# A recurrent scan on one core: TensorE's loop written out, and one routed product per half

**Profiler page.** The page is one execution under the profiler, slowest core; times in us unless marked ns, Lnnn a source line. Parts: engine busy times, 40 slices in busy tenths (PEclk is TensorE's granted clock), DMA queues, the critical chain, the costliest instruction groups (busy, mean ns, idle before and its releaser), DMA issues. The chain is left out here.

```text
span 1873.7 us, 42952 instructions
## 1 busy us (share of the span) xinstructions
PE 1649.1 (88%) x13554; PEld 1083.3 (58%) x13554; DVE 1386.5 (74%) x2482; ACT 836.1 (45%) x1490; POOL 1209.7 (65%) x1123
## 2 busy tenths in 40 slices
PE   7999999469989989899899899899899999398774
PEld 5666666236656656556566566566566665265773
DVE  4556555459969979879789789799799998286654
ACT  2555545224434434434344344344344444265566
POOL 6544420148868868868778688688688887462430
PEclk9999999779989989989999899899899999699997
DMA  3233232354534644545445364355355551431007
GB/s 120 64 87 86 70 88 77 95 100 97 115 73 107 117 75 108 111 71 108 104 93 100 90 112 95 75 115 104 87 115 99 99 114 37 114 104 30 1 1 202
DMA packets 176567, 171.47 MB, mean 92 GB/s; under 512 B 61557, under 2 KB 160368, under 8 KB 166788
## 3 DMA queue, kind: packets, MB, share of 16 engines
q1 hardware_dynamic: 171124, 167.95, 40.7%
q0 software_dynamic: 5120, 1.05, 0.6%
q10 hardware_dynamic: 144, 0.01, 0.0%
HBM read 139.74 MB, written 44.02 MB: 98 GB/s over the span
## 5 line engine op out<-in xcount | busy, mean ns | idle before, releaser
L777 POOL TENSOR_TENSOR keep<-S,route 128x512 f32<-128x512 f32 x576 | 607.1, 1076 | 0.0
L773 POOL TENSOR_TENSOR decayed<-S,brep 128x512 f32<-128x512 f32 x288 | 374.5, 1300 | 253.3 <-DVE S L936 223.6
L866 PEld LDWEIGHTS ps<-delta,KV 16*128 16x128 f32 x4608 | 308.9, 189 | 320.6 <-DVE delta L924 173.6
L866 PE MATMUL ps<-delta,KV 16*128 16x128 f32 x4608 | 422.0, 301 | 76.8 <-issue 53.5
L930 DVE TENSOR_TENSOR ps<-ps,route 128x512 f32<-128x512 f32 x576 | 399.8, 694 | 93.9 <-ACT ps L802 85.2
L802 ACT ACTIVATE ps<-ps 128x512 f32<-128x512 f32 x288 | 167.6, 582 | 675.4 <-PE ps L866 675.4
L936 DVE TENSOR_TENSOR S<-ps,keep 128x1024 f32<-128x1024 f32 x288 | 352.6, 1224 | 26.0
L850 PE MATMUL ps<-KV,consts_sb 128*128 128x512 f32 x576 | 299.8, 602 | 17.1 <-DVE zero L961 17.1
L920 DVE TENSOR_TENSOR ps<-ps,S 128x512 f32<-128x512 f32 x288 | 202.6, 704 | 59.2 <-DVE S L936 48.6
L854 PE MATMUL ps<-zero 128*128 128x512 bf16 x576 | 224.4, 390 | 0.0
L278 POOL DMA_INDIRECT xcat<-emb_dram,rel_g x128 | 127.8, 999 | 120.8 <-DVE xcat L302 80.9
(11 more groups left out here) (174 smaller groups left out, 1669.2 us busy)
## 6 DMA issues: line engine op xcount, KB each, us to landing
brep<-beta_dram SPq DMA_DIRECT2D x288, 256.0 KB, 4.8
kvb_dram<-opb SPq DMA_DIRECT2D x144, 96.0 KB
route<-route_dram SPq DMA_DIRECT2D x72, 128.0 KB, 2.9
out_dram<-held SPq DMA_DIRECT2D x36, 256.0 KB, 3.1
keyT_dram<-kT SPq DMA_DIRECT2D x18, 256.0 KB, 2.4
beta_dram<-kvb_dram SPq DMA_DIRECT2D x18, 256.0 KB
KV<-kvb_dram SPq DMA_DIRECT2D x288, 16.0 KB
KV<-kvb_dram SPq DMA_DIRECT2D x36, 128.0 KB
```

The lines of the kernel that those rows point to most:

```text
L773: nc.gpsimd.tensor_tensor(decayed[:, X], S[:, at(1, X)], brep[:, (r // 2) % 2, r % 2, X * UNIT:(X + 1) * UNIT], ALU.mult).then_inc(decayed ...
L777: nc.gpsimd.tensor_tensor(grouped(keep[:, at(a, X)]), grouped(S[:, at(a, X)]), weight(r, 1, a, X), ALU.mult).then_inc(keep_ready, 1)
L866: mm = nc.tensor.matmul(ARG[a][X][:, u * P:(u + 1) * P], KV[32 * c:32 * c + 16, r // TG, r % TG, 2 * X + m, :], delta[32 * c:32 * c + 16, ...
```

**Old kernel.**

| what | before |
|---|---|
| median of 3 runs | 1878.46 us (1871.96 to 1882.34) |
| profiled execution: its time, its span | 1875.47 us, 1873.7 us |
| busy: TensorE matmul, weight load | 1649.1 us (88%), 1083.3 us (58%) |
| busy: VectorE, GpSimd, ScalarE | 1386.5 us (74%), 1209.7 us (65%), 836.1 us (45%) |
| mean granted TensorE clock | 0.949 of full speed |

**Computes.**

```python
def step(S, inp):
    logits_t, k_t, v_t, beta_t, q_t = inp
    _, idx = jax.lax.top_k(logits_t, TOP_K)
    mask = jnp.zeros_like(logits_t).at[rows, idx].set(1.0)
    sm = jax.nn.softmax(logits_t, axis=-1)
    uw = mask * sm
    uw = uw / (uw.sum(-1, keepdims=True) + 1e-08)
    kn = k_t / (jnp.linalg.norm(k_t, axis=-1, keepdims=True) + 1e-06)
    retrieved = jnp.einsum('bnij,bnj->bni', S, kn)
    delta = v_t - retrieved
    outer = delta[..., :, None] * kn[..., None, :]
    S_upd = jnp.tanh(beta_t[..., None] * S + outer)
    w = uw[..., None, None]
    S_new = (1.0 - w) * S + w * S_upd
```

**Patch.** The routing weights are transposed by a matmul with a permutation matrix (a fifth block of the constants) in place of the identity, so that their slots stand in the order of the state columns. One product on VectorE then covers the whole half, after the residual, and one on GpSimd covers the whole of what is kept. TensorE's loop over the bodies becomes a loop of the program that builds the kernel, so its nine bodies stand one behind the other.

```diff
@@ -103,8 +103,9 @@
         wout_sb, wout_in = sb(whole, "wout_sb", [P, D]), sem("wout_in")
 
         scan = whole.enter_context(ExitStack())
-        consts_sb, consts_in = sb(scan, "consts_sb", [P, 4, P]), sem("consts_in")
+        consts_sb, consts_in = sb(scan, "consts_sb", [P, 5, P]), sem("consts_in")
         spread_v, spread_b, mask = consts_sb[:, 0, :], [consts_sb[:, 1 + X, :] for X in range(2)], consts_sb[:, 3, :]
+        by_place = consts_sb[:, 4, :]
         KV = sb(scan, "KV", [P, 2, TG, XM, P])
         KT_COL = 2 * TG * SLOTS
         KT_AT = EARLY - 5 * NB * KT_COL
@@ -628,10 +629,11 @@
                 @block.tensor
                 def _(pe):
                     pe.wait_ge(route_ready, 1)
+                    pe.wait_ge(consts_in, 16)
                     for k in range(3):
-                        nc.tensor.transpose(
-                            ps[0:NB * CT, k, 0:P],
-                            rank[:, CT * k:CT * k + CT, :].rearrange("p t n -> p (t n)"), ident[:]).then_inc(route_ps, 1)
+                        nc.tensor.matmul(
+                            ps[0:NB * CT, k, 0:P], rank[:, CT * k:CT * k + CT, :].rearrange("p t n -> p (t n)"),
+                            by_place, start=True, stop=True).then_inc(route_ps, 1)
 
 
         with scan:
@@ -666,9 +668,9 @@
             def grouped(x):
                 return x.rearrange("p (s n i) -> p s n i", n=NB, i=NS)
 
-            def weight(r, h, a, X):
-                w = route[:, r // TG, (r % TG) // 2, :, r % 2, h, 8 * a + 4 * X:8 * a + 4 * X + 4]
-                return w.rearrange("p n s -> p s n").unsqueeze(3).to_broadcast([P, 4, NB, NS])
+            def weight(r, h, X):
+                w = route[:, r // TG, (r % TG) // 2, :, r % 2, h, 8 * X:8 * X + 8]
+                return w.rearrange("p n s -> p s n").unsqueeze(3).to_broadcast([P, 8, NB, NS])
 
             R = [ps[:, X, 0:2 * P] for X in range(2)]
             ARG = [[ps[:, 2 + X, :] for X in range(2)], [ps[:, 5 + 2 * X, :] for X in range(2)]]
@@ -773,9 +775,8 @@
                         nc.gpsimd.tensor_tensor(
                             decayed[:, X], S[:, at(1, X)],
                             brep[:, (r // 2) % 2, r % 2, X * UNIT:(X + 1) * UNIT], ALU.mult).then_inc(decayed_ready, 1)
-                        for a in (1, 0):
-                            nc.gpsimd.tensor_tensor(grouped(keep[:, at(a, X)]), grouped(S[:, at(a, X)]),
-                                                    weight(r, 1, a, X), ALU.mult).then_inc(keep_ready, 1)
+                        nc.gpsimd.tensor_tensor(grouped(keep[:, of_half(X)]), grouped(S[:, of_half(X)]),
+                                                weight(r, 1, X), ALU.mult).then_inc(keep_ready, 1)
 
                     def body(i):
                         for r in range(BODY):
@@ -906,9 +907,8 @@
                     retrieve(0, 0, 0)
                     open_arg(1, 0)
                     spread_beta(0, 0, 1)
-                    with pe.Fori(0, BODIES - 1) as i:
-                        body(i, False)
-                    body(BODIES - 1, True)
+                    for i in range(BODIES):
+                        body(i, i == BODIES - 1)
                     retrieve(T, 0, 1)
 
                 @block.vector
@@ -925,21 +925,20 @@
                             delta[:, 2 * X:2 * X + 2, r % TG, :], R[X].rearrange("p (m f) -> p m f", m=2),
                             mask.unsqueeze(1).to_broadcast([P, 2, P]), ALU.mult).then_inc(delta_ready, 1)
 
-                    def scaled(t, r, a, X):
-                        dve.wait_ge(tanh_ready, t * 4 + (2 * X + (1 if a else 2) + PRIMED))
-                        nc.vector.tensor_tensor(grouped(NEW[a][X]), grouped(NEW[a][X]), weight(r, 0, a, X),
+                    def scaled(t, r, X):
+                        dve.wait_ge(tanh_ready, t * 4 + (2 * X + 2 + PRIMED))
+                        nc.vector.tensor_tensor(grouped(new_half(X)), grouped(new_half(X)), weight(r, 0, X),
                                                 ALU.mult).then_inc(scaled_ready, 1)
 
                     def new_state(t, X):
-                        dve.wait_ge(scaled_ready, t * 4 + (2 * X + 2))
-                        dve.wait_ge(keep_ready, t * 4 + (2 * X + 2))
+                        dve.wait_ge(scaled_ready, t * 2 + (X + 1))
+                        dve.wait_ge(keep_ready, t * 2 + (X + 1))
                         nc.vector.tensor_tensor(S[:, of_half(X)], new_half(X), keep[:, of_half(X)],
                                                 ALU.add).then_inc(state_ready, 2)
 
                     def half(t, r, X, other, last):
-                        scaled(t, r, 1, X)
                         residual(other[0], r + (1 if X else 0), 1 - X)
-                        scaled(t, r, 0, X)
+                        scaled(t, r, X)
                         new_state(t, X)
                         if not last:
                             decay(other[0] + (1 - X), X)
@@ -1588,7 +1587,7 @@
     wb = A(L0_attn_W_beta).reshape(NB, NS, -1)
     proj = np.concatenate([kv[:, 0].reshape(NB * NS, -1), kv[:, 1].reshape(NB * NS, -1), wb.reshape(NB * NS, -1),
                            A(L0_attn_W_q), A(L0_attn_W_router)], 0).T
-    consts = np.zeros((128, 4, 128), np.float32)
+    consts = np.zeros((128, 5, 128), np.float32)
     for g in range(4):
         for k in range(4):
             consts[16 + 8 * (k % 2) + 2 * g + k // 2, 0, 32 * k + 4 * g:32 * k + 4 * g + 4] = 1.0
@@ -1596,6 +1595,9 @@
             consts[32 * k + 16 + g, 3] = 1.0
         for X in range(2):
             consts[32 * X + 48 + g, 1 + X, 32 * g:32 * g + 32] = 1.0
+    for b in range(128):
+        a, X = b // 8 % 2, b // 4 % 2
+        consts[b, 4, b // 16 * 16 + 8 * X + 4 * (a if X else 1 - a) + b % 4] = 1.0
     up = A(L0_ffn_up_w).transpose(2, 0, 1)
     arrays = {
         "patches": feat,
```

**Predicted.** TensorE was taken to set each half of the scan. 1878 us less 69 net for the turns, plus 3 for the products, gave about 1812; with smaller turns elsewhere it predicted 1806 us, 1784 to 1840 at 8 in 10.

**After the run.** The kernel now needs 4.3% less time.

The kernel before took 1879.99 us (median of 4 runs, 1871.96 to 1882.34) and the kernel after 1796.58 us (4 runs, 1795.58 to 1799.37). The ratio of the means is 0.9566, with a 95% interval of 0.9535 to 0.9597: 83 us faster by the medians, 78.5 us by the spans of the two profiled executions (1873.7 and 1795.2 us).

The account below looks back on a forecast made before the run.

Parts of the forecast that it names:

- The turn's price: TensorE's scan loop, jump back: about 11.5 us a turn, seven or eight turns, 80 to 92 us removed, all on the path.
- the net of 69 us: Scan loops: what the removal of TensorE's turns gains after 16 us is put back for the other engines' turns.
- The turns of the other engines: Scan loops of the other three engines, so far hidden under TensorE's: 2 us a turn, 16 us, put back.
- TensorE as the floor of a half: Scan in steady state: TensorE's back-to-back matmuls set a half's 3.86 us; VectorE, about 3.8 us, stands just below.
- The joined products: VectorE's routed products: two of 694 ns become one of 1224 ns, saving some 0.15 us a half, but TensorE floors it.
- the wait for the second tanh: Scan: the wide product must wait for ScalarE's second tanh; counted as plus 3 us.
- The chain behind the 3 us: Outer product, two tanh, product and sum, retrieval to next outer: about 7.75 us for two halves, level with 7.72.
- The way to slower: Eight-group products on VectorE or GpSimd run worse, 0.4 us a half, 115 us lost, about 1924 us; slower 0.05.
- The likeliest case of 1806 us: Whole kernel: 1806 us, with smaller turns elsewhere than the 2 us a turn put back in the sum of about 1812.

**Why the prediction was right, and which steps of it missed.**

The main cause of the outcome is that TensorE's loop was written out, so that TensorE no longer turns (jumps back to the start of its body of 16 steps). At each of its seven turns in the kernel before, TensorE stood without instructions (its matmuls idle for 5.38 and 2.20 us at one of them, while packets came over an instruction queue) and went on at a lowered clock (mean 0.72 over 18 us). That made the two halves there, taken together, 10.4 to 11.5 us longer than two others, 77.2 us in all; the span fell by 78.5 us. With the loop alone put back into the kernel after, it took 1868.6 us; with TensorE written out and the old products it took 1798.6 us, level with the whole change; and with three jumps in place of seven the scan was 32.3 us longer than with none.

- **The turn's price** was forecast as about 11.5 us, seven or eight times, 80 to 92 us, all of it on the path. It was seven times 11.0 us, 77.2 us. The mechanism held. The term was a little too large, since one turn near the upper end was taken for all, and since 85.2 us that VectorE waited for the tanh were used as the price (the net of 69 us is 85.2 less 16), though only 73.6 of them lie at the turns.
- **The turns of the other engines** were forecast to come out from under TensorE's and to give back 2 us each, 16 us in all. This step failed. With TensorE written out, VectorE, ScalarE and GpSimd still jump back, and the first tanh comes 3.87 us after the one before where the bodies meet; behind the start of the scan no distance is over 3.96 us. The term is zero. It had no row behind it, only bounds.
- **TensorE as the floor of a half** held. The distance from one half's first tanh to the next's was 3.869 us before and 3.870 us after, though the products were joined. With 0.43 us of TensorE's work taken from each half it fell to 3.70 us, and then VectorE had no wait for another engine and TensorE waited.
- **The joined products** were forecast to save VectorE 0.15 us a half, hidden under TensorE, and the wait for the second tanh to cost 3 us. The saving in busy time is there (two times 694 ns became one of 1232 ns), but little of it is a saving in the round, the time from one half to the next on VectorE: with TensorE's work cut, joined and split products differed by 0.025 us a half in the mean and by 0.05 in the median, in one run of each. The wait for the second tanh cost nothing either: the mean distance between the tanh grew by 0.001 us. The chain behind the 3 us was added up wrongly, as 1.50, 1.1, 2.5 and 2.4 us make 7.50 and not 7.75, so by its own terms it lay below the 7.72 us of two halves and not level with them.
- **The way to slower**, that products over eight groups run worse than two over four, did not come about: VectorE's is shorter, as above, and GpSimd was busy for 40 us less.

The likeliest case of 1806 us meant a gain of 72 us, and the medians gave 83. Part of the nearness is luck, as the errors ran against each other: 8 us too much on the turns (85.2 against 77.2), and 16 and 3 us given back that never were.

The Trainium skill, on its page "Runtime: NRT & Kernel Launch", section "Instruction fetch mechanics", says that instructions are fetched ahead in sequence and that a taken branch to a place outside what is held must wait for a DMA. The trace agrees with it for TensorE: idle with no other releaser behind each jump, and 24 more packets on an instruction queue with seven turns than with none (121 against 97). A body holds some 2,425 matmuls and weight loads on TensorE (21,822 in nine bodies); VectorE has 159 counted instructions in a body before and 127 after, and only TensorE's jump cost time. Whether the length of the body is what tells the two apart was not tried.

**What to carry to other kernels.**

Look for a loop's turn before tuning its body: find one instruction that ticks once a round, list the distances between its starts, and price the few that stand out. Write out the loop of the engine that stands still there; a loop of several bodies a pass takes its share of the gain. On an engine near its limit, price a join of two instructions by the distances between starts and not by durations, and ask first which engine sets the round.

**What the runs showed of the hardware.**

- A jump back cost TensorE more than its idle time. The matmuls behind it ran at a lowered clock (the mean over 18 us was 0.72, and two matmuls of 512 columns took 1.91 us instead of 1.02), so that the half behind the late one was late again, by 1.2 to 2.5 us.
- Jumps that brought a packet of instructions fewer were cheaper. With the loop put back into the kernel after, five jumps began with one packet of 16 KB and cost 9.3 to 9.7 us, and two began with two packets and cost 11.6 and 12.2 us. All seven of the kernel before began with two and cost 10.4 to 11.5 us.
- The same drop of the clock came without a jump: in one execution of the kernel before with only TensorE written out, TensorE waited 3.42 us for ScalarE at the start of the scan; behind that the clock's mean over 26 us was 0.61, and three halves took 7.01, 7.01 and 6.39 us.
- Writing the loop out brought fewer instruction bytes over the instruction queue, not more: 1.59 MB against 1.98 MB, and 1.79 MB with three jumps.
- VectorE starts an instruction before the one ahead of it has ended where it doesn't need its result (a 0.70 us product was followed 0.59 us after its start), and 0.1 to 0.2 us after its end where it does (0.10 us from a product to the sum, 0.19 us from the sum to the next decay).
